# Weight sums and weight quantisation moved to two queues and separate buffers, first rows staged in fp32, early tiles of the second stage loaded sooner

## What was changed

- The plan of the weights (weight_plan) takes the buffers by use: sums and quantisation have two buffers each while they are mixed. A buffer from which W1 is quantised is free once VectorE has rounded it (s_wr): the rounded values and the clipped ones lie in three small buffers of their own (wtmp), and the store reads from those.
- A load that follows a sum in its buffer is issued by ScalarE behind that sum. The others stay with the SyncE queue.
- The first 8 blocks of rows and R come in fp32 by the SyncE queue, in buffers that are otherwise used later, and ScalarE casts them to bf16. Before, GpSimd's queue loaded them with a cast on the way. GpSimd's loads of the later rows start when the eighth block has landed.
- y1t's buffers are dealt out differently; tiles 2 and 3 of the second stage are loaded behind the last product with R, tile 4 sooner than before. VectorE's moments of tiles 2 and 3 run in the attention stage.
- The transposes of the first pairs (t_behind, t_first) are issued half a tile later, and x_transp(0) stands ahead of the last av.

```diff
+def t_first(i):
+    return [("h", i - 1, 0)] if i % 2 == 0 and i >= 4 else []
+
 def t_behind(i, sup):
+    if i == 1:
+        return [("h", 0, sup - 4)] + ([("x", 2)] if sup == 4 else []) if sup >= 4 else []
+    if i == 2:
+        return ([("h", 1, sup - 1)] if 1 <= sup <= 4 else []) + ([("x", 3)] if sup == 4 else [])
...
     for n in range(32):
-        kept.append(load(n))
-        sum_of(kept[-1])
-    kept = kept[28:]
+        c = load(n, [(n + 2) % 4])
+        kept.append(c)
+        sum_of(c, keep=n >= 30)
+    kept = kept[30:]
     sums = [32 + n + 16 * h for n in range(16) for h in range(2)]
-    todo = list(range(28))
-    for c in kept:
-        quant(c)
-        sum_of(load(sums.pop(0)))
-    while todo:
-        quant(load(todo.pop(0)))
-        if len(sums) > 4:
-            sum_of(load(sums.pop(0)))
...
+    todo = list(range(30))
+    last = []
+    for n in range(64):
+        if n < 56 and (n * 32) // 56 != ((n + 1) * 32) // 56:
+            quant(kept.pop(0) if kept else load(todo.pop(0), [0, 1] if len(todo) > 4 else [0, 1, 2, 3]))
+        else:
+            c = load(sums.pop(0), [2, 3] if len(sums) > 8 else [0, 1, 2, 3])
+            sum_of(c, keep=len(sums) < 4)
+            last.append(c)
...
+W_SP = sorted([c for c in W_LOADS if c.prev is None or c.prev.free[0] != "sum"],
+              key=lambda c: -1 if c.prev is None else c.prev.freed_at)
+W_NEXT = {c.prev.free[1] - 1: c for c in W_LOADS if c.prev is not None and c.prev.free[0] == "sum"}
...
         def y1t(sl):
             if sl < 2:
                 return wslot(sl)
+            if sl < 4:
+                return big[:, 34816 + 4096 * (sl + 4):36864 + 4096 * (sl + 4)].bitcast(F32)
             if sl < 5:
-                return med[:, 19456 + 2048 * (sl - 2):19456 + 2048 * (sl - 1)].bitcast(F32)
+                return med[:, 23552:25600].bitcast(F32)
             if sl < 6:
                 return ost(0)
-            return big[:, 32768 + 4096 * sl:32768 + 4096 * sl + 2048].bitcast(F32)
+            return med[:, 19456 + 2048 * (sl - 6):19456 + 2048 * (sl - 5)].bitcast(F32)
...
         def sync_prog(q):
...
+            for k in range(4):
+                enc_stage(k)
+            for d in range(8):
+                q.dma_start(rstage(d), r_mat[128 * d:128 * (d + 1), :]).then_inc(s_rld[d], 16)
...
+            for k in range(4, 8):
+                enc_stage(k)
...
-            for c, p in zip(W_LOADS, W_PREV):
-                if p is not None:
-                    kind, n = p.free
-                    if kind == "sum":
-                        q.wait_ge(s_wabs, n)
+            for c in W_SP:
+                if c.prev is not None:
+                    kind, n = c.prev.free
+                    if kind == "q1":
+                        q.wait_ge(s_wr, n)
                     elif kind == "hi":
                         q.wait_ge(s_whi, n)
                     else:
-                        q.wait_ge(s_wst[p.slot], 16 * n)
+                        q.wait_ge(s_wst[c.prev.slot], 16 * n)
                 q.dma_start(wslot(c.slot), w_src(c.chunk)).then_inc(s_wld[c.slot], 16)
...
             y1_load(1)
             q.wait_ge(s_ps, ps.index["E", NG - 1, 7] + 1)
+            y1_load(2)
+            y1_load(3)
             q.dma_start(b1st, b1r_i[:, :]).then_inc(s_brow, 16)
             q.wait_ge(*av_done[LASTG - 1])
...
-            for n in range(8):
+            for n in range(6):
                 w2_load(n)
-            q.wait_ge(*av_done[NT - 1])
-            for k in range(2, 5):
-                y1_load(k)
-            q.wait_ge(s_ost[0], 16 * (NT // 2))
-            for k in range(5, 8):
-                y1_load(k)
-            for n in range(8, 14):
+            q.wait_ge(s_exp, n_exp)
+            y1_load(4)
+            y1_load(5)
+            for n in range(6, 14):
                 w2_load(n)
+            y1_load(6)
+            y1_load(7)
...
         def gpsimd_prog(q):
...
-            for k in range(4):
-                enc_load(k)
-            for d in range(8):
-                q.dma_start(Rsb(d), r_mat[128 * d:128 * (d + 1), :]).then_inc(s_rld[d], 16)
-            for k in range(4, NT):
-                enc_load(k)
+            q.wait_ge(s_est[7], 16)
+            for k in range(8, NT):
+                enc_load(k)
...
         def scalar_prog(q):
...
                         q.activation(junk[:, :], wslot(c.slot), AF.Abs, saturate=False,
                                      accum_out=colab[j // 32][:, j % 32:j % 32 + 1]).then_inc(s_wabs, 1)
+                        if j in W_NEXT:
+                            q.wait_ge(s_wabs, j + 1)
+                            q.dma_start(wslot(c.slot), w_src(W_NEXT[j].chunk)).then_inc(s_wld[c.slot], 16)
...
+            def enc_cast(k):
+                q.wait_ge(s_est[k], 16)
+                q.copy(etm(k).rearrange("p (a b) -> p a b", a=4), estage(k)).then_inc(s_ec, 1)
+
+            for k in range(4):
+                enc_cast(k)
+            for d in range(8):
+                q.wait_ge(s_rld[d], 16)
+                q.copy(Rsb(d), rstage(d)).then_inc(s_rca, 1)
...
             for o in range(NT):
+                if o < 4:
+                    enc_cast(4 + o)
...
         def vector_prog(v):
...
+                    if j >= 3:
+                        v.wait_ge(s_w1st[j % 3], 16 * (j // 3))
+                    rounded(j % 3, c).then_inc(s_wr, 1)
+                    v.wait_ge(s_wr, j + 1)
+                    limited(j % 3, wtmp(j % 3).bitcast(F8)).then_inc(s_wq, 1)
...
                 if o == LASTG + 2:
                     xprep_b(0)
                     xprep_a(1)
+                    moments(2)
+                if o == LASTG + 3:
+                    moments(3)
...
                 if s < NP:
                     red(a, 0)
-                    if a + 2 < NT:
+                    if s and a + 2 < NT:
                         moments(a + 2)
```

More of the change, by code:

```diff
@@ L115, with __init__ @@
 class Chunk:
-    def __init__(self, chunk, slot):
+    def __init__(self, chunk, slot, nth, prev):
         self.chunk = chunk
         self.slot = slot
-        self.nth = 0
+        self.nth = nth
+        self.prev = prev
         self.free = None
+        self.freed_at = None
 def weight_plan():
     loads, steps, stores = [], [], []
-    on_slot = [0] * 4
-    stored = [0] * 4
+    held = [None] * 4
+    busy = [False] * 4
     count = {"sum": 0, "q1": 0, "pair": 0}
[L130 to L138, removed]
+    landed = [0] * 4
@@ L139, in load, with release @@
+    def load(chunk, slots):
+        slots = [x for x in slots if not busy[x]]
+        slot = min(slots, key=lambda x: (-1 if held[x] is None else held[x].freed_at, x))
+        old = held[slot]
+        c = Chunk(chunk, slot, old.nth + 1 if old else 1, old)
+        held[slot] = c
+        busy[slot] = True
         loads.append(c)
         return c
[L142 to L147, removed]
+    def release(c, kind, n):
+        c.free = (kind, n)
+        c.freed_at = len(steps)
+        busy[c.slot] = False
@@ L148, in sum_of @@
+    def sum_of(c, keep=False):
         steps.append(("sum", count["sum"], c, None))
         count["sum"] += 1
-        c.free = ("sum", count["sum"])
+        if not keep:
+            release(c, "sum", count["sum"])
     def quant(c):
-        steps.append(("q1", len(stores), c, None))
-        store(c)
+        steps.append(("q1", count["q1"], c, None))
+        count["q1"] += 1
+        stores.append(c)
+        release(c, "q1", count["q1"])
     def pair(lo, hi):
-        steps.append(("qa", len(stores), lo, hi))
@@ L158, in pair @@
-        steps.append(("qb", len(stores), lo, hi))
+        steps.append(("qa", count["pair"], lo, hi))
         count["pair"] += 1
-        hi.free = ("hi", count["pair"])
-        store(lo)
+        release(hi, "hi", count["pair"])
+        steps.append(("qb", count["pair"] - 1, lo, hi))
+        stores.append(lo)
+        landed[lo.slot] += 1
+        release(lo, "st", landed[lo.slot])
     kept = []
     for n in range(32):
-        kept.append(load(n))
-        sum_of(kept[-1])
-    kept = kept[28:]
+        c = load(n, [(n + 2) % 4])
@@ L183, in weight_plan @@
-    for n in range(14):
[L184 to L194, removed]
+    todo = list(range(30))
[7 more added lines that the diff above has]
+            last.append(c)
@@ new lines, in weight_plan @@
+    last = last[-4:]
+    pair(last[0], last[1])
+    pair(last[2], last[3])
+    for n in range(14):
+        lo = load(32 + n, [0, 1, 2, 3])
+        pair(lo, load(48 + n, [0, 1, 2, 3]))
+    return loads, steps, stores, landed
+W_LOADS, W_STEPS, W_STORES, W_LANDED = weight_plan()
+W_SP = sorted([c for c in W_LOADS if c.prev is None or c.prev.free[0] != "sum"],
+              key=lambda c: -1 if c.prev is None else c.prev.freed_at)
+W_NEXT = {c.prev.free[1] - 1: c for c in W_LOADS if c.prev is not None and c.prev.free[0] == "sum"}
@@ L263, in build_nc @@
         s_encld = [sem(f"s_encld{j}") for j in range(8)]
```

(102 more changed lines are left out.)

24 lines of the change are left out of this document (9 added, 15 removed).

## The computation

```python
# x: (8, 4096, 1024) fp32; R: (1024, 1024); W1: (4096, 1024); W2: (1024, 4096)
def attn(x, R):
    s = (x @ R) @ x^T + causal_mask          # (n, n), no 1/sqrt(d)
    return softmax(s, axis=2) @ x

def bitlinear(x, W, b):
    w_scale = clip(mean(abs(W)), EPS)
    Wq = clip(round(W / w_scale), -1, 1) * w_scale          # ternary weights
    x_scale = clip(max(abs(x), axis=-1), EPS)
    xq = clip(round(x * (127 / x_scale)), -128, 127) * (x_scale / 127)
    return xq @ Wq^T + b

x = layernorm(x + attn(x, R))
x = layernorm(x + bitlinear(gelu(bitlinear(x, W1, b1)), W2, b2))
```

## The kernel as it stood

| what | value |
|---|---|
| time, median of 3 runs | 1645.07 us |
| lowest and highest of the 3 | 1643.82 and 1779.19 us |
| time of the profiled execution | 1648.63 us |
| its span on the slowest core | 1647.1 us |
| spans of all cores | 1632.7 to 1647.1 us |
| mean granted TensorE clock, by core | 0.974 to 0.978 |
| TensorE busy | 1541.8 us (94%) |
| VectorE busy | 922.7 us (56%) |
| ScalarE busy | 641.1 us (39%) |
| GpSimd busy | 242.5 us (15%) |
| moved by DMA | 182.54 MB, mean 111 GB/s |

### One profiled run, no edit

One profiled execution on the slowest core, in us unless ns is written; L12 is line 12 of the kernel. 1 busy time (PEld: TensorE's weight loads), 2 busy tenths in 40 slices (PEclk: granted clock), 3 DMA queues, 4 the chain that ended last, 5 costly groups with the idle time before them and its releaser, 6 DMA issues.

```text
span 1647.1 us, 24787 instructions; the slowest of 8 cores (1632.7 to 1647.1 us)
## 1 busy us (share of the span) xinstructions
PE 1541.8 (94%) x7988; PEld 736.5 (45%) x7988; DVE 922.7 (56%) x1787; ACT 641.1 (39%) x1062; POOL 242.5 (15%) x284
## 2 busy tenths in 40 slices
PE   6999678978899999986999999999999999999997
PEld 3545333433454454433444444444444444444443
DVE  2433233433445354416776787677668766876665
ACT  1456242541432333343344344434443444344432
POOL 3100000000134444011010111111111111111000
PEclk9999889988899999997999999999999999999999
DMA  9987254664234434946032243134224421431011
GB/s 147 227 230 202 63 154 148 207 201 137 89 125 129 155 107 139 262 139 174 17 90 59 57 103 90 39 78 103 78 34 96 103 71 33 103 94 48 14 39 52
DMA packets 55325, 182.54 MB, mean 111 GB/s; under 512 B 6688, under 2 KB 6688, under 8 KB 55200
## 3 DMA queue, kind: packets, MB, share of 16 engines
q1 hardware_dynamic: 32032, 108.61, 21.3%
q0 software_dynamic: 18560, 55.58, 18.4%
q10 hardware_dynamic: 4608, 16.78, 2.5%
HBM read 146.34 MB, written 45.09 MB: 116 GB/s over the span
## 4 chain that ended last, share of the span: by engine, by line
PE 80%; DMA 11%; DVE 3%; issue 3%; ACT 2%; DVEq 0%; POOL 0%; ACTq 0%; POOLq 0%; SPq 0%
PE bank L1343 27%; PE pav L1384 23%; PE pav L1277 10%; PE bank L1253 10%; PE bank L1237 5%; DMA med<-w1t 5%; DMA w1q_h<-med 4%; PE bank L1310 2%; DMA med<-w2t 2%; PE bank L1335 1%; PE bank L1215 1%; PE bank L1225 1%; DVE med L865 1%; DVE med L868 1%; PE bank L1203 1%
## 5 line engine op out<-in xcount | busy, mean ns | idle before, releaser
L1253 PE MATMUL bank<-big,med 128*128 128x512 bf16 (+3 forms) x1152 | 259.6, 372 | 2.4 <-ACT med L796 2.4
L1343 PE MATMUL bank<-big,med 128*128 128x512 fp8e4 x1024 | 240.5, 384 | 0.0
L1343 PE MATMUL bank<-big 128*128 128x512 fp8e4 x1024 | 238.1, 381 | 0.0
L1277 PE MATMUL pav<-big,med 128*128 128x512 bf16 x1056 | 236.7, 383 | 1.4 <-ACT med L717 1.4
L1384 PE MATMUL pav<-big,med 128*128 128x512 fp8e4 x1024 | 228.8, 379 | 1.1 <-DVE big L1040 0.9
L775 ACT ACTIVATE big<-bank,stats 128x512 f32<-128x512 f32 x128 | 87.9, 687 | 301.9 <-PE bank L1343 217.6
L1384 PE MATMUL pav<-big 128*128 128x512 fp8e4 x768 | 173.6, 379 | 0.9 <-ACT med L846 0.9
L1277 PEld LDWEIGHTS pav<-big,med 128*128 128x128 bf16 x1056 | 103.8, 99 | 124.8 <-issue 6.8
L1253 PEld LDWEIGHTS bank<-big,med 128*128 128x128 bf16 x1152 | 109.8, 101 | 108.7 <-issue 12.1
L1384 PEld LDWEIGHTS pav<-big,med 128*128 128x128 f16 x1024 | 99.8, 98 | 119.2 <-issue 2.0
L1343 PEld LDWEIGHTS bank<-big,med 128*128 128x128 bf16 x1024 | 97.7, 99 | 109.9 <-issue 12.1
(11 more groups left out here) (116 smaller groups left out, 1657.6 us busy)
## 6 DMA issues: line engine op xcount, KB each, us to landing
med<-w1t SPq DMA_DIRECT2D x60, 512.0 KB, 5.7
med<-w2t SPq DMA_DIRECT2D x60, 512.0 KB, 4.8
y1pre_h<-med ACTq DMA_DIRECT2D x32, 512.0 KB, 4.9
med<-y1pre_h SPq DMA_DIRECT2D x24, 512.0 KB, 4.7
med<-enc POOLq DMA_DIRECT2D x24, 512.0 KB, 5.9
med<-b2r_i POOLq DMA_DIRECT2D x24, 512.0 KB, 5.6
out<-med SPq DMA_DIRECT2D x24, 512.0 KB, 3.0
big<-enc POOLq DMA_DIRECT2D x32, 256.0 KB, 23.7
```

Of the source, the lines that this page charges most:

```text
L1253: mm = t.matmul(b[:, 0:w], encR(e)[:, 128 * (qi % 4):128 * (qi % 4 + 1)], efm(e, 512 * s, 512 * s + w), start=(e == 0), stop=(e == 7))
L1277: mm = t.matmul(pav[:, 512 * hf:512 * (hf + 1)], AT_sb(p)[:, 128 * n:128 * (n + 1)], etm(bb)[:, 512 * hf:512 * (hf + 1)], start=(last == 1 ...
L1343: mm = t.matmul(bank[pf.slot[i, sup]][:, :], xf[:, 128 * d:128 * (d + 1)], w1tb(d)[:, 512 * sup:512 * (sup + 1)], start=False, stop=(d == 7))
```

## Measured

The edit saved 3.9% of the run time.

| | before | after |
|---|---|---|
| time, median of 4 | 1645.38 us | 1587.4 us |
| executions with the same clock on all cores | 1643.82 to 1645.7 us | 1576.51 and 1577.94 us, and a fifth outside the median, 1573.68 us |
| ratio, 95% interval | | 0.9613 [0.9515, 0.9711] |
| span of the profiled execution, slowest core | 1647.1 us | 1595.3 us |
| TensorE busy | 1541.8 us (94%) | 1546.9 us (97%) |

The kernel is 3.9% faster.

The account below looks back on a forecast made before the run. TensorE, busy for 94% of the span, was taken to set the time, leaving its idle time and slow stretches to win. Gains of 37 + 10 + 11 + 2 + 2 = 62 us took 1645 to 1583 us, range 1561 to 1612.

Parts of the forecast that it names:

- idle time behind the weights: Attention stage: TensorE's second-hand waits for ScalarE, behind W1 stores in the load queue; three quarters of 49.5 us back, 37 us.
- clock: Two stretches of 60 us at granted clock 0.83, 20 us of full-speed time missing; about half under real work, 10 us back.
- the seam between the stages: Seam to feed-forward: TensorE waits 14.6 us for VectorE's quantised rows; earlier tile loads and later transposes bring 11 us back.
- the start: Kernel start: 9.5 us wait for the first rows; a plain fp32 load is sooner but a cast follows, 2 us gained.
- small waits: Smaller waits of the same kind as the others: 2 us gained.
- strongest counter-case: First 100 us: full DMA engines delay loads, ScalarE's stalls grow by some 25 us, seam half mended: 1620 us; within 2%: 0.13.

## Review

### Why the prediction came out near, and which steps of it missed

The prediction was 1583 us, and the kernel took 1587.4 us (median of four), 1577 us in the two fastest of the four. It was a sum of five gains: idle time behind the weights, clock, the seam between the stages, the start, and small waits. The first was right, the clock and the seam were set too low, and the start had the wrong sign. That the total came within 6 us of either figure is in part luck, since these errors went in opposite directions.

**The main cause of the measured gain** is that a buffer from which W1 has been quantised is loaded again when VectorE has rounded it and no longer when the store of the result has landed. Put into the old kernel alone, with the old plan and one load queue, this took the time from 1648.5 us to about 1600 us. Taken out of the new kernel alone, one changed wait, it took the time from 1577 us to between 1611.7 and 1621.3 us. TensorE's idle time between 60 and 420 us was 58.5 us before, 23.0 us with the release alone, 12.8 us in the new kernel, and 52.6 us in the new kernel without it. In the old kernel's trace the path can be read: a chunk is rounded, clipped and stored (2.2 us), a chunk to be summed is loaded (4.7 us), ScalarE sums it and only then copies, and TensorE, which waited 7.75 us, goes on. With the release alone the load follows the rounding directly.

**The idle time behind the weights: right in size, one of its two reasons wrong.** The prediction took 37 us of idle time back and gave two reasons: the release after rounding, and the sums' loads in a queue and buffers of their own. With the change to the weights alone, the idle time between 60 and 420 us fell by 42 us (58.5 to 16.3 us). But the second queue had almost no part in it: with all loads in one queue again, in the order in which the buffers come free, the kernel took 1578 us in place of 1577 us. The buffers kept apart by use and the new order, or the queue, make up the 9 us that the release alone does not bring; these were not run apart. It also named only ScalarE as the engine that hands the wait on. When the release was taken out, VectorE waited 90.6 us for chunks of W1 and TensorE 21.0 us for VectorE's evacuation of score banks, though the sums had their own queue.

**The clock that comes back with the idle time: mis-sized.** The prediction took 10 us, half of what the clock lacked in two stretches of 60 us, and nothing for the rest of the attention stage or for the seam. With the change to the weights alone, TensorE's busy time for the same matmuls fell by 15 us (1541.8 to 1526.4 us), and with the seam's change alone by another 7 us. The stretches bear it out: summed over 60 to 420 us, what the granted clock lacked to 1.00 was 29 us before (0.49 x 60, idle time included), of which the two stretches of the prediction are 20 us, and 9 us with the weights changed (0.15 x 60). The granted clock was 0.83 from 180 to 240 and from 360 to 420 us, which as a mean of the full and the half clock is a third of each stretch at the half, and 0.97 and 1.00 with the weights changed. Behind TensorE's wait that ended at 223.8 us it was 0.50 and 0.59 for two stretches of 5 us, and then 1.00 again; the work that follows such a gap is paid at that rate. The Trainium skill describes this state (TensorE: Matmul & The Clock Gate, section "Part 1: The HAM clock gate (the "warmup" mystery)"): TensorE is throttled to 1.2 GHz by default and its activity releases it to 2.4 GHz. The trace agrees: 0.50 behind the gap, 1.00 after a stretch of work.

**The seam between the stages: right mechanism, half the size.** The prediction took 11 of the 14.6 us of waits for VectorE's quantised rows. Its reason was that VectorE, in order, stands before the moments of a tile whose load starts late: in the old trace VectorE waits 20.7 us there for the tile's transfer, and with the seam changed it has no such wait. The seam's part alone made the kernel 22.6 us faster. The idle time between 660 and 780 us fell from 19.7 to 4.9 us, and the clock there rose from 0.91 to 1.00, worth 7 us of TensorE's busy time. The prediction had read the two longest waits; it had 2 us for all small waits of the kernel, of which the seam has four (0.7 to 2.3 us each, all put down to ScalarE), and nothing for the clock there.

**The start: wrong in sign.** The prediction gave the plain fp32 load and the cast by ScalarE 2 us of gain. With the first rows and R loaded by GpSimd with a cast on the way again, the kernel took 1566.8 to 1570.4 us, 7 to 11 us less than with the change (7 us by the times, 11 us by what each saves against its own kernel before). The first block landed 1.6 us sooner, and ScalarE's table load (1.28 us) and the cast (1.04 us) behind it ate that. The prediction had priced the cast and not the table load, and had named the rest only in its strongest counter-case: later loads start later while the DMA engines are full. TensorE's idle time in the first 120 us was 24.8 us with the fp32 start and 19.2 us without, in the mean of the eight cores, and on core 3 the clock from 60 to 120 us was 0.94 against 1.00. Most of this lies between 100 and 120 us, where TensorE waits for ScalarE behind the first sums; the first chunk of the weights was asked for at 44.1 us in place of 37.5 us. That the later chunk is what opens the gap is not shown, as the weights' change with the old start has such a gap too.

**The sum.** Weights 57, seam 22.6 and start -7 to -11 make 69 to 73 us, beside 68 us measured (1645 to 1577 us). Weights and seam hardly act on each other: the kernel with both and the old start is 79 us faster than before, which is the sum of the two run alone (57 + 22.6). The predicted 62 us came close because three terms were too low, idle time by 4 to 5, clock by 5 and seam by 12 us, and the start was 9 to 13 us too high. The 2 us of small waits were not measured apart.

### What to carry to other kernels

When a stage streams chunks through a few buffers and writes results back, look at what frees a buffer: if it is the landing of a store, copying the small result to a buffer of its own first and freeing the large one at the last read can be worth more than a further queue (48 us here, against nothing measurable for the queue). A wait that the profile puts on a compute engine's copy may be a DMA wait of the step that stands before that copy in the same in-order program; ask for that engine's own longest waits before pricing it. Add the clock to every long gap that is closed, and take a part of a change that only moves bytes to another engine as a cost until the first stretch of the trace says otherwise: here dropping it gave 7 to 11 us more.

### What the runs showed of the hardware that was not expected

ScalarE's first table load took 1.28 us and was placed behind the wait for the first block, not ahead of it: ScalarE had nothing to do for 6.54 us, then loaded the table, then cast. The Trainium skill gives the same time for it (ScalarE: Activation LUTs, section "What ACT_TABLE_LOAD costs", 1283 ns); that the load can stand behind a wait and be on the critical path was seen here.

In the new kernel the load queue waited 324.4 us in total for VectorE's rounding, and with one queue for all loads 150.9 us for sums and 141.7 us for roundings, with the loads of the sums behind them: 1577 and 1578 us. In the old kernel it waited 232.6 us for stores, and to take the stores out of that wait gave 48 us. So the total of a queue's waits did not tell their price, nor did what stands behind them in the queue. What told it was the chain of work that ended last: the store stood in it between the rounding of one chunk and the load of the next.
